# GpSimd reports a landed gather at the head of its pause instead of behind the next group's preparations

## The chip, the cores and the metric

The kernel runs on one core of a Trainium2 chip. The metric is the device time of one execution in microseconds (us), taken as the median of several runs. Alongside stands one profiled execution, from which all rows come.

## The reference, cut to what matters

The program is one graph layer on 6250 nodes of 256 features with 200,000 edges, sorted by destination. The input is layer-normalised. A graph attention step and a second, dense mixing step are added to it, and a mixture of experts with two experts per node follows. The change touches the attention step:

```python
Wh = (h @ W).reshape(N, HEADS, OUT_CH)
Wh_i = Wh[edge_row]
Wh_j = Wh[edge_col]
e = jnp.einsum('ehd,hd->eh', Wh_i, a_src) + jnp.einsum('ehd,hd->eh', Wh_j, a_dst)
e = jax.nn.leaky_relu(e, negative_slope=ALPHA)
e = jnp.exp(e - jnp.max(e, axis=0, keepdims=True))
e_sum = jax.ops.segment_sum(e, edge_row, num_segments=N)
alpha = e / (e_sum[edge_row] + 1e-15)
h_new = jax.ops.segment_sum(Wh_j * alpha[..., None], edge_row, num_segments=N)
```

(`src` is passed as `edge_row` and `dst` as `edge_col`.) The row `Wh[edge_col]` of every edge has to be fetched from a table in device memory.

## The kernel before

The kernel has three stages. The first normalises the input, projects it and writes a table of 260 numbers per node (the 256 of `Wh` and four attention terms), while VectorE sorts the edges. The second, the **edge stage**, goes through the sorted edges, and beside it works through the dense mixing step. The third adds everything up and runs the experts.

In the edge stage the 200,000 edges are cut into groups of 512 (`NGR` = 391 groups). A group is fetched by GpSimd with four indirect DMAs of 128 rows each (`U` = 4, line 886) into one of four buffers, `G[:, k.slot]`. VectorE, TensorE and ScalarE consume the groups in `STEPS` = 440 steps. There are more steps than groups because a group that spans two tiles of result rows is worked on twice. VectorE waits for a group on the semaphore `landed` (ahead of line 1557). When it has multiplied a group's rows with their weights (line 1567, `weigh`) it raises `gw_done`, which frees buffers.

GpSimd's program for group `k` is `gather(k)`. It goes group by group, four groups to a turn of a loop. Its parts are:

- a **register load** (line 877): from the fifth group on it reads from a table how many steps must be done before buffer `k.slot` is free;
- **`take_index(k + 1)`** (lines 871 and 872, through `alone` at lines 522 and 523): a wait that the buffer's last fetch has landed, and a copy of the next group's four index columns;
- the **wait for a free buffer** on `gw_done`;
- a wait that the own indices are copied (through `alone` again);
- **`report`** (lines 894 and 895): a wait that the fetch of group `k - 1` has landed, and an increment of `landed`. An even group does this ahead of its four DMAs, an odd one behind its third;
- the **four DMAs** (line 886).

GpSimd has two parts in the profile. What it computes and the DMAs whose descriptors it makes are rows of POOL. Register instructions, asserts and semaphore instructions run on its sequencer and are rows of POOLq. The pause that this document is about is the time in which an even group waits for the landing of the odd group ahead of it and issues nothing. The loop is

```python
with pool.Fori(1, NGR // 4) as i:
    for s in range(4):
        gather(At(i, s, 4))
```

SyncE's queue loads row numbers (`load_row`) and units of the dense mixing step beside it on queues of its own. The code of the functions that are touched:

Of the kernel before, what the change touches and what calls it, by code (L numbers as in the profile page):

```python
# [145 lines left out]
def _build(nc, t, ctx):  # L146
# [373 lines left out]
    def alone(engine, s, value):  # L520

        engine.wait_ge(s, value)
        engine.sem_inc(idle, 1)
# [226 lines left out]
    def _(pool):  # L750
# [118 lines left out]
        def take_index(k):  # L869
            if k.after(4):  # L870
                alone(pool, gathered[k.slot], 16 * U * k.lap)
            pool.tensor_copy(ixbuf[:, k.slot, :].bitcast(I32), col_step[:, bass.ds(k.n, 1), :].rearrange("p a u -> p (a u)")).then_inc(idx_ready, 1)

        def gather(k):

            if k.after(4):
                free = pool.value_load(first_step[0:1, bass.ds(k.n - 3, 1)], min_val=1, max_val=STEPS)
            if (k + 1).inside(NGR):
                take_index(k + 1)
            if k.after(4):  # L880
                pool.wait_ge(gw_done, free)
            alone(pool, idx_ready, k.n + 1)
            if k.slot % 2 == 0 and k.after(1):
                report(k + -1)
            for u in range(U):
                pool.indirect_dma_start(G[:, k.slot, u, :], None, table,  # L886
                                        bass.IndirectOffsetOnAxis(ap=ixbuf[:, k.slot, u:u + 1].bitcast(I32), axis=0)
                                        ).then_inc(gathered[k.slot], 16)
                if u == 2 and k.slot % 2 == 1:
                    report(k + -1)  # L890

        def report(k):

            pool.wait_ge(gathered[k.slot], 16 * U * (k.lap + 1))
            pool.sem_inc(landed, 1)  # L895

        take_index(At(0, 0, 4))
        for s in range(4):
            gather(At(0, s, 4))
# [3 lines that stand above are left out]
        for s in range(NGR % 4):  # L903
            gather(At(NGR // 4, s, 4))
# [1392 lines left out]
```

## Time and profile before

| what | us |
|---|---|
| median of 3 runs | 3824.69 (3819.59 to 3826.46) |
| the profiled execution | 3829.53 |
| its span, first to last instruction | 3827.8 |
| busy: TensorE / VectorE / GpSimd / ScalarE | 2908.0 / 2744.5 / 2174.6 / 1937.6 |
| first and last gather DMA (line 886) starts at | 520.6 and 3057.3 |

The span is that of the profiled execution, from its first to its last instruction, and 1.73 us lie around it. Busy times are sums over the whole span, and the three stages have different limits. So the stage of the change has to be read by itself.

### The profile page before, as it was taken

The page shows a single profiled execution, that of the slowest core. Times are in us where ns is not written, and L with a number is a line of the kernel's source. Part 1 is how long each engine was busy: PE and PEld are TensorE (multiplying, and loading weights), DVE is VectorE, ACT ScalarE, POOL GpSimd, SP SyncE. Part 2 cuts the span into 40 slices and gives each one's busy share as a digit, 9 for nine tenths or more (in the row PEclk, how much of TensorE's full clock was granted, in tenths as well). Part 3 has the DMA queues.
Part 4 walks back from the last instruction along what each step waited for, and adds up shares of the span by engine and source line. Part 5 has one row for each costly group of instructions (what it writes and reads, how often), then busy time and mean ns, then how long its engine had stood idle before and what let it go on. Part 6 is the DMA issues. An engine that isn't in the chain of part 4 may idle for free. (4 is left out here: it accounts for less than half of the span.)

```text
span 3827.8 us, 80191 instructions
## 1 busy us (share of the span) xinstructions
PE 2908.0 (76%) x17657; PEld 2065.8 (54%) x17657; DVE 2744.5 (72%) x6376; ACT 1937.6 (51%) x5742; POOL 2174.6 (57%) x2438
## 2 busy tenths in 40 slices
PE   3888637677777766668898889999885546888995
PEld 1434324444444444446776667777664335776994
DVE  8999987777777777778787878887875574545222
ACT  4877613333333333335565656665653314565773
POOL 5877746666666666666666666666666622323142
PEclk8888768888888888889999999999997778998997
DMA  2222234444444444444444444444444343445354
GB/s 63 100 99 93 83 97 122 122 132 121 120 132 119 124 128 122 120 129 118 114 119 117 118 117 118 118 120 121 116 116 104 96 157 117 133 128 162 100 176 121
DMA packets 326431, 452.92 MB, mean 118 GB/s; under 512 B 79020, under 2 KB 261482, under 8 KB 326052
## 3 DMA queue, kind: packets, MB, share of 16 engines
q0 software_dynamic: 85552, 236.37, 22.3%
q1 hardware_dynamic: 217896, 194.32, 17.7%
q10 hardware_dynamic: 22860, 20.83, 1.9%
q8 instruction: 48, 0.79, 0.1%
q14 instruction: 75, 0.61, 0.1%
HBM read 366.49 MB, written 84.82 MB: 118 GB/s over the span
## 5 line engine op out<-in xcount | busy, mean ns | idle before, releaser
L886 POOL DMA_INDIRECT room<-table,room x1564 | 1515.5, 969 | 939.3 <-DMA room<-table,room 520.3
L2048 PE MATMUL bank<-room 128*128 128x260 f32 x3520 | 1017.4, 440 | 422.9 <-DVE room L1567 313.4
L2048 PEld LDWEIGHTS bank<-room 128*128 128x128 f32 x3520 | 729.4, 218 | 564.4 <-issue 446.4
L1567 DVE TENSOR_TENSOR room<-room,bank 128x1024 f32<-128x1024 f32 x440 | 533.1, 1212 | 11.3 <-ACT bank L1109 9.4
L1109 ACT ACTIVATE bank<-room 128x16 f32<-128x16 f32 x440 | 81.8, 186 | 789.2 <-DVE room L1561 781.4
L1584 DVE TENSOR_TENSOR room<-bank,room 128x1024 f32<-128x1024 f32 x392 | 476.7, 1216 | 0.0
L1557 DVE TENSOR_REDUCE room<-bank 128x32 f32<-128x128 f32 x440 | 125.4, 285 | 372.9 <-POOLq L895 334.1
L1102 ACT ACTIVATE spare<-away,ones 128x512 bf16<-128x512 bf16 x440 | 317.6, 722 | 55.9 <-ACT away L1099 9.6
L1099 ACT ACTIVATE away<-spare,minus_p 128x512 bf16<-128x512 bf16 x440 | 313.8, 713 | 0.9 <-DMA spare<-rows_dram 0.8
L1886 DVE TENSOR_TENSOR planes<-bank,spare 128x256 f32<-128x256 f32 x119 | 50.5, 424 | 347.3 <-PE bank L2244 303.2
L2082 PE MATMUL bank<-ident,room 128*128 128x128 f32 x1764 | 254.5, 294 | 32.8 <-DVE room L1587 32.1
L1177 ACT ACTIVATE room<-bank 128x512 f32<-128x512 f32 (+1 forms) x588 | 244.0, 483 | 17.1 <-ACT room L1164 12.5
L2057 PE MATMUL bank<-room 128*33 128x512 f32 (+1 forms) x1568 | 248.3, 438 | 0.0
L2082 PEld LDWEIGHTS bank<-ident,room 128*128 128x128 f32 x1764 | 205.7, 149 | 78.6 <-issue 78.4
L1976 PE MATMUL bank<-room 128*128 128x264 f32 (+1 forms) x588 | 241.2, 548 | 7.7 <-ACT room L1010 7.6
L2232 PE MATMUL bank<-room 128*128 128x128 f32 x1904 | 236.8, 278 | 0.0
L1117 ACT ACTIVATE bank<-room 128x96 f32<-128x96 f32 x392 | 97.6, 249 | 273.3 <-DVE room L1587 269.2
L2244 PE MATMUL bank<-room 128*128 x952 | 226.9, 380 | 6.7 <-DVE planes L1886 5.2
L2232 PEld LDWEIGHTS bank<-room 128*128 128x128 f32 x1904 | 227.2, 195 | 0.1
L2093 PE MATMUL bank<-room,kvm 128*33 128x128 f32 x3136 | 219.7, 285 | 0.0
L1575 DVE TENSOR_TENSOR agg<-agg,bank 128x260 f32 x440 | 187.0, 425 | 39.4 <-issue 21.5
L958 POOL DMA_INDIRECT col_step<-y_dram,room x98 | 97.2, 992 | 201.9 <-issue 167.9
(321 smaller groups left out, 4920.6 us busy)
## 6 DMA issues: line engine op xcount, KB each, us to landing
spare<-rows_dram SPq DMA_DIRECT2D x440, 128.0 KB
room<-table,room POOLq DMA_INDIRECT x1564
kv_dram<-room SPq DMA_DIRECT2D x49, 324.0 KB, 2.2
room<-kv_dram SPq DMA_DIRECT2D x196, 81.0 KB
y_dram<-planes SPq DMA_DIRECT2D x119, 128.0 KB, 1.8
room<-xs_dram ACTq DMA_DIRECT2D x110, 128.0 KB, 2.2
q_dram<-room SPq DMA_DIRECT2D x49, 192.0 KB, 1.9
room<-q_dram SPq DMA_DIRECT2D x196, 48.0 KB
```

The costliest lines, as they stand in the source:

```text
L886: pool.indirect_dma_start(G[:, k.slot, u, :], None, table, bass.IndirectOffsetOnAxis(ap=ixbuf[:, k.slot, u:u + 1].bitcast(I32), axis=0)).t ...
L1099: o.mark(act.activation(away[:, s % 2, :], rows_b[:, s, :], ACT.Abs, bias=minus_p[:, 0:1]))
L1102: act.activation(OHT[:, s, :, :].rearrange("p u n -> p (u n)"), away[:, s % 2, :], ACT.Relu, scale=-1.0, bias=ones[:, 0:1]).then_inc(oht_d ...
L1177: act.activation(featT[:, s % 2, lo:lo + w, :].rearrange("p c n -> p (c n)"), pbank[3 + j][:, 0:w * P], ACT.Copy).then_inc(ft_copied, 1)
L1567: dve.tensor_tensor(Gw[:, h, :, 0:C].rearrange("p u (h d) -> p u h d", h=GH), G[:, bass.ds(slot, 1), :, 0:C].rearrange("p a u (h d) -> p ( ...
L1584: dve.tensor_tensor(f.rearrange("p h (d i) -> p h d i", i=MD), over(y, [[XD, 2], [0, h], [1, MD]]), over(x, [[XD, 2], [1, h], [1, MD]]), A ...
L1976: ins = pe.matmul(out, xnT[:, s, c, :], w[:, c, :], start=(c == 0), stop=(c == 1 and bias is None))
L2048: ins = pe.matmul(pbank[1 + h][:, 0:TW], OH[:, s, u, :], Gw[:, h, u, :], start=(u == 0), stop=(u == U - 1))
L2057: ins = pe.matmul(pbank[bnk][HEAD2 * hh:HEAD2 * hh + V1, 0:MAIN if bnk == 5 else HEAD2], v1, f, start=False, stop=False, skip_group_check= ...
L2082: ins = pe.transpose(pbank[3 + j][:, x * P:(x + 1) * P], src, ident[:])
L2232: ins = pe.matmul(pbank[4 + n % 2][:, c * P:(c + 1) * P], w1_t[:, n % 2, kc * HID + c * P:kc * HID + (c + 1) * P], xT_t[:, n % 2, kc, :], ...
L2244: ins = pe.matmul(pbank[6 + n % 2][:, 0:C], h_t[:, n % 2, c, :], w2[:, bass.ds(e, 1), c, :].rearrange("p a n -> p (a n)"), start=(c == 0), ...
```

## The change

In `gather(k)`, the call of `report(k - 1)` of the even groups moves from the place just ahead of the four DMAs to the head of the function, ahead of the register load, `take_index(k + 1)` and the wait for a free buffer. Odd groups are left as they are. No instruction is added or taken away.

```diff
         def gather(k):
 
+            if k.slot % 2 == 0 and k.after(1):
+                report(k + -1)
             if k.after(4):
                 free = pool.value_load(first_step[0:1, bass.ds(k.n - 3, 1)], min_val=1, max_val=STEPS)
             if (k + 1).inside(NGR):
                 take_index(k + 1)
             if k.after(4):
                 pool.wait_ge(gw_done, free)
             alone(pool, idx_ready, k.n + 1)
-            if k.slot % 2 == 0 and k.after(1):
-                report(k + -1)
             for u in range(U):
                 pool.indirect_dma_start(G[:, k.slot, u, :], None, table,
```

## Rows read from the trace of the kernel before

**Rows 1.** Busy time by stage: engine busy (x instructions), granted clock, DMA share, GB/s.
```profile
0.00:520.00 520.00, 346.39 (x916) 168.81 (x916) 492.68 (x487) 328.21 (x1425) 362.17 (x267) 0.82 0.24 85
520.00:1700.00 1180.00, 831.76 (x4266) 500.22 (x4267) 899.49 (x2271) 441.50 (x1236) 739.69 (x920) 0.85 0.47 124
1700.00:2900.00 1200.00, 1055.65 (x8483) 830.75 (x8481) 940.14 (x2388) 711.98 (x1964) 755.20 (x916) 0.95 0.45 118
3072.00:3828.00 756.00, 576.49 (x3627) 498.57 (x3626) 322.71 (x998) 404.37 (x978) 215.66 (x211) 0.89 0.44 138
```

**Rows 2.** Waits: engine, line, releaser; us in total, times, longest.
```profile
POOL room L886 <- DMA room<-table,room: 520.3, 227, 5.3
DVE room L1557 <- POOLq L895: 334.1, 160, 7.0
POOL room L886 <- DVE room L1567: 26.2, 40, 2.4
```

**Rows 3.** Timeline of GpSimd: start, duration, instruction, idle time before it and releaser.
```profile
1522.85 0.97 POOL L886 DMA_INDIRECT room<-table,room  x1 [2.48 <-DMA room<-table,room]
1524.13 0.95 POOL L886 DMA_INDIRECT room<-table,room  x1 [0.30 <-issue]
...
1526.63 0.95 POOL L886 DMA_INDIRECT room<-table,room  x1 [0.30 <-issue]
1527.58 0.19 POOL L872 COPY room<-col_step 128x4 int32 x1
1527.93 0.98 POOL L886 DMA_INDIRECT room<-table,room  x1 [0.16 <-issue]
...
1531.72 0.94 POOL L886 DMA_INDIRECT room<-table,room  x1 [0.30 <-issue]
1532.65 0.20 POOL L872 COPY room<-col_step 128x4 int32 x1
1535.29 0.97 POOL L886 DMA_INDIRECT room<-table,room  x1 [2.43 <-DMA room<-table,room]
```

**Rows 4.** Sequencer instructions, 1530 to 1535.5 us: ns min/median/max, first and last start.
```profile
L877 POOLq FUSED_REGOPS  x2: 57/104/152, 1530.6 to 1531.0; - x2
L877 POOLq TENSOR_LOAD <-tables x1: 286/286/286, 1530.7 to 1530.7; - x1
L877 POOLq SEQ_ASSERT  x1: 18/18/18, 1531.2 to 1531.2; - x1
L872 POOLq FUSED_REGOPS  x1: 55/55/55, 1531.3 to 1531.3; - x1
L523 POOLq EVENT_SEMAPHORE  x2: 17/30/43, 1531.2 to 1531.5; - x2
L895 POOLq EVENT_SEMAPHORE  x2: 17/17/17, 1530.0 to 1534.5; - x2
```

**Rows 5.** Register loads and reports of the whole run, by their lines.
```profile
L877 POOLq TENSOR_LOAD <-tables x387: 283/289/515, 546.1 to 3047.8; - x194
L895 POOLq EVENT_SEMAPHORE  x391: 17/17/17, 529.0 to 3060.0; - x196
```

**Rows 6.** A pause put down to VectorE: timeline, and reports and semaphores, 1852.8 to 1858.
```profile
1857.69 0.97 POOL L886 DMA_INDIRECT room<-table,room  x1 [2.35 <-DVE room L1567]
L895 POOLq EVENT_SEMAPHORE  x2: 17/17/17, 1853.3 to 1856.9; - x2
L523 POOLq EVENT_SEMAPHORE  x2: 17/30/42, 1854.9 to 1855.2; - x2
```

**Rows 7.** The stage's first gather: semaphore instruction, and the timeline, 519 to 521.
```profile
L523 POOLq EVENT_SEMAPHORE  x1: 17/17/17, 519.8 to 519.8; - x1
519.51 0.39 POOL L872 COPY room<-col_step 128x4 int32<-128x4 int32 x2 [1.75 <-DVE col_step L1481]
520.60 1.20 POOL L886 DMA_INDIRECT room<-table,room  x1 [0.70 <-POOL room L872]
```

**Rows 8.** VectorE's first instruction of a step, 520 to 1700, then 1700 to 2900.
```profile
L1557 DVE TENSOR_REDUCE room<-bank 128x32 f32<-128x128 f32 x206 | 58.4, 283 | 170.5 <-POOLq L895 161.0 <-PE bank L2036 6.7 <-issue 2.5
L1557 DVE TENSOR_REDUCE room<-bank 128x32 f32<-128x128 f32 x205 | 58.6, 286 | 133.6 <-POOLq L895 111.9 <-DVE room L1613 12.2 <-PE bank L2036 7.3
```

## Prediction

> **What bounds the kernel now.** I first split the span into its stages. The edge stage, 520 to about 3072 us, holds two thirds of the time. In it no engine is busy throughout: VectorE works 76% of the first part (899 of 1180 us) and 78% of the second, GpSimd 63% in both, and TensorE reaches 88% only in the second part, where the dense mixing step adds work [rows 1]. So shares don't tell what paces the stage, and the waits come next. VectorE waits 334.1 us for the report of line 895. GpSimd waits 520.3 us for its own gathers to land, and only 26.2 us for VectorE [rows 2]. The consumer waits for the producer, and the producer for its own transfers.
>
> The timeline of GpSimd shows the cycle. It handles two groups between pauses. From one pause's end to the next it goes from 1522.85 to 1535.29, 12.44 us: eight descriptor-making DMAs of about 0.95 us, ordinary gaps of 0.30 us, two short copies, and then a pause of 2.43 us [rows 3]. There is such a pause at every even group from the third on, 195 of them (groups 2, 4, ... 390, counting from zero). 520.3 us over 195 is 2.67 us each, so the ordinary pause of 2.4 us is nearly the mean one. The gathers run from the first DMA at 520.6 [rows 7] to the last report at 3060.0 [rows 5]: 2539 us, or 13.0 us for each of 195 pairs, against 12.44 for the undisturbed pair. So GpSimd's own cycle is about 96% of the stage's pace.
>
> What ends a pause? The index copy runs at 1532.65, the moment the last DMA ends. The report comes at 1534.5 and the next DMA starts at 1535.29, 0.8 us behind it [rows 3, 4]. Line 877, 872 and 523's instructions for that group lie at 1530.6 to 1531.5, while GpSimd still made descriptors [rows 4]. The sequencer had run ahead: everything that the change puts behind the landing was done three microseconds before the landing, under the DMAs.
>
> Is the free buffer ever last? Of the 40 waits put down to VectorE, most must be ordinary gaps of 0.3 us: n pauses of 2.3 us and 40 - n gaps of 0.3 give 26.2 at n = 7 [rows 2, 3]. In one of the seven, the pause to 1857.69, the last semaphore step ahead of the report is at 1855.2 and the report at 1856.9 [rows 6]. So there too the sequencer had passed the buffer's wait 1.7 us before the landing; VectorE's multiplication merely ended nearby. I take it that the landing ends every pause.
>
> **The change, part by part.** The report moves up past four things. It gains nothing where the landing is last: the report can't come before the landing, and it already comes with it. So VectorE gets its groups no earlier after a landing than now, and the 334.1 us it waits are not shortened.
>
> What the moved wait now holds back is all that stands behind it in the sequencer's order. An even group's load, index copy and semaphore steps can begin only at the landing, and the DMAs follow them. The trace shows that this wait does hold the sequencer: the odd group's report at 1530.0 waits for the even landing, and the first instruction of the next group's load comes at 1530.6, behind it [rows 4]. Step by step, from the run at 1530.6: two register operations (57 and 152 ns), the load (286), the assert (18), the register operation of the copy (55) and two semaphore instructions (17 and 43) [rows 4]. That is 0.63 us of durations, and 0.9 us from the first start (1530.6) to the last start (1531.5), since gaps lie between. To this comes one more gap, behind the report. 0.9 less 0.585 (the durations without the last) over six gaps is about 0.05. I take **0.95 us for each pause**.
>
> The 0.8 us from the last semaphore step to the DMA stay as they are, only they now follow line 523 in place of line 895. The copy itself (0.2 us) could add to this. The stage's first gather shows it does not: its copies run from 519.51 to 519.90, the semaphore step is at 519.8, and the DMA starts at 520.60, again 0.8 us behind that step [rows 7]. So the copy is hidden in the DMA's own start-up. Uncovered, it would cost 0.20 plus the gap of 0.16 behind a copy [rows 3], which makes 1.31 us the upper bound. The lower bound is 0.63, the durations with no gap.
>
> Register loads number 387, one for each group from the fifth on [rows 5]. The even ones among groups 4 to 390 are 194. Group 2 has a pause but no load, some 0.3 us, once. The sum is 194 x 0.95 + 0.3 = **185 us**; its bounds are 194 x 0.63 = 122 and 194 x 1.31 = 254.
>
> [...]
>
> What is late next? The four DMAs of an even group, its odd follower's, and with them both landings: the whole pair moves from 12.44 to 13.39 us. Odd groups' loads stay under the even group's DMAs, so they cost nothing. SyncE's queues are not passed by anything; the row loads follow VectorE's pace. Does other work cover the 0.95? Only where another engine already paces the stage. VectorE's wait on reports is 161.0 us in 520 to 1700 and 111.9 us in 1700 to 2900 [rows 8], so there is slack in both parts, and making GpSimd slower uses none of it. The pauses above 2.43 us (2.67 in the mean) speak of landings that are late among other traffic. A slower pace might give some of that back, at most 195 x 0.24 = 47 us; I count none.
>
> The third stage, 756 us, starts when the last step is done and is untouched. The profiled execution took 3829.53 us, 1.73 more than its span; with 185 it takes 4014. The median of the runs lies 4.84 below that execution, so I forecast **4009 us**, 4.8% slower.
>
> **The rivals.**
>
> *The second part is paced by others (0.08).* TensorE is busy 88% there and VectorE 78% [rows 1], and a free-buffer wait might hide in the longer pauses. If the dense part absorbed the whole cost, the 91 or so pauses of 1700 to 2900 (1200 us at 13.1) would give back 86 us: 3923. For it speaks the busy TensorE; against it, the report wait of 111.9 us there [rows 8], which a co-limiting consumer would not have.
>
> *The copy is not hidden (0.08).* Then a pause costs 1.31 us, and the time is 3825 + 254 = 4079. Rows 7 speak against it, though only with one case [rows 7].
>
> *The load runs ahead of the landing after all (0.03).* If the wait sat with a queued instruction and the sequencer read on past it, load and copy would still be done under the pause, and nothing would change: 3825. Against it stands the order of starts in the rows, report at 1530.0, load behind it [rows 4]. The Trainium skill's page Advanced Engine Details and Errata (Sequencer and Instruction Queues) says that engine instructions wait for semaphores in their queue while the sequencer can read on. By that rule the moved wait would be harmless if an engine instruction carried it; here the report is an instruction of the sequencer itself, and the load behind one such report did not start ahead of it [rows 4].
>
> *Faster (0.03).* If the buffer's wait did end pauses, reports are held up by it, and reporting first would let VectorE start a step earlier. All the time GpSimd lost to VectorE is 26.2 us [rows 2], so the best case is 3825 - 26 = 3799. It decides only from the point at which the buffer comes free more than 0.95 us behind the landing in most pauses; the pause of rows 6 has it 1.7 us ahead of it.
>
> **How the numbers follow.** The forecast has 0.78, with its own range from 3947 (0.63 a pause) to 4044 (1.13, half of the copy exposed). The range, 3945 to 4060, takes this in, part of the first rival (an absorption of half) and part of the second; no change, faster and the full prices of those two are left out, about 2 in 10. Three runs of this kernel lie within 0.18% of each other, so 0.2% is about what can be told from no change. Slower by more than that: 0.78 + 0.08 + 0.08 = 0.94. Within: 0.03. Faster: 0.03.
>
> **What the changed profile would show.** Right: in every even pause the report is followed by the load's register operations, then line 523, then the DMA, with some 1.7 us from report to DMA in place of 0.8. The pause is then near 3.4 us in place of 2.43 and an undisturbed pair 13.4 us. Line 886's waits on its own landings grow by about 185 us, VectorE's waits on line 895 grow by a similar sum, and the first and third stage keep their lengths. Wrong: loads that start ahead of the landing; a pause of 3.4 us but VectorE's waits unchanged and the stage hardly longer (others pace it); index copies that end just 0.16 us before the DMA (the copy is on the path); or pauses that shrink elsewhere because landings come sooner at the slower pace.

## The result, and the profile after

The change makes the kernel slower: 3993.62 us in the median of 8 runs against 3823.45 in 8 runs of the kernel before, a ratio of 1.0446 (95% interval 1.0435 to 1.0458), or 170 us. The profiled execution took 3992.51 us with a span of 3990.7, which is 163 us more than the span before. That profile of before lay 6 us above its median, and so the two differences are not the same.

The timeline of GpSimd after, through one undisturbed pair of groups (start, duration, instruction, idle time and releaser):

```profile
1539.28 0.97 POOL L886 DMA_INDIRECT room<-table,room  x1 [0.63 <-POOL room L872]
...
1544.00 0.19 POOL L872 COPY room<-col_step 128x4 int32 x1
1544.36 0.98 POOL L886 DMA_INDIRECT room<-table,room  x1 [0.16 <-issue]
...
1548.14 0.94 POOL L886 DMA_INDIRECT room<-table,room  x1 [0.30 <-issue]
1551.86 0.18 POOL L872 COPY room<-col_step 128x4 int32 x1 [2.78 <-DMA room<-table,room]
1552.66 0.97 POOL L886 DMA_INDIRECT room<-table,room  x1 [0.62 <-POOL room L872]
```

The pair takes 13.38 us, from 1539.28 to 1552.66, where it took 12.44 [rows 3]. Its eight DMAs are as they were. The index copy of the even group, which used to run the moment the last DMA ended, now runs at 1551.86, after the landing. The sequencer's instructions in that pause, again by their lines (the load is now line 879):

```profile
L895 POOLq EVENT_SEMAPHORE  x1: 17/17/17, 1550.9 to 1550.9; - x1
L879 POOLq FUSED_REGOPS  x2: 57/104/152, 1551.0 to 1551.4; - x2
L879 POOLq TENSOR_LOAD <-tables x1: 286/286/286, 1551.1 to 1551.1; - x1
L879 POOLq SEQ_ASSERT  x1: 18/18/18, 1551.6 to 1551.6; - x1
L872 POOLq FUSED_REGOPS  x1: 55/55/55, 1551.7 to 1551.7; - x1
L523 POOLq EVENT_SEMAPHORE  x2: 17/30/43, 1551.6 to 1551.9; - x2
```

The report comes at 1550.9, 1.8 us behind the end of the last DMA, as before. Then the whole run of [rows 4] follows it, one after another, and the DMA starts at 1552.66: 1.77 us from report to DMA where it was 0.8. The waits of the whole run, and the reports' first and last start:

```profile
POOL room L872 <- DMA room<-table,room: 566.5, 193, 4.6
POOL room L886 <- POOL room L872: 119.2, 191, 0.7
DVE room L1557 <- POOLq L895: 488.8, 185, 7.8
```

```profile
L895 POOLq EVENT_SEMAPHORE  x391: 17/17/17, 530.9 to 3226.3; - x196
```

The wait on the landings is now put down to the copy of line 872, and the DMAs wait for that copy: 685.7 us together, where line 886 waited 520.3 [rows 2]. VectorE waits 488.8 us for reports, 155 us more than before. The last report comes at 3226.3 instead of 3060.0 [rows 5], 166 us later; from there to the end of the span it is 764.4 us, against 767.8. So all of the loss lies in the edge stage.

The stage can be taken apart by adding up, over the 195 pauses of each trace, from the starts and ends of their instructions, the time from the last DMA's end to the report (the landing) and from the report to the next DMA. The second sum goes from 153.1 to 343.9 us, which is 190.8 more. The landings go from 407.8 to 386.5, which is 21.3 less. The pairs' DMAs with their gaps take 5.0 us less. That is 164.5 in all, against 164.3 by which the time from the first gather to the last report grew.

The prediction read what ends a pause from a few pauses; the traces show it for all 194 that have a register load. Before, the load starts at least 2.5 us ahead of the report, and line 523's last step at least 1.68 us ahead of it, so the buffer's wait never ended last. After, every load starts 0.08 to 0.17 us behind the report.

### The profile page after: what moved, and what is told of

It reads as the page before. It is cut to its first block and busy times, and to the rows that moved or that the text cites. A ratio compares the mean times of both kernels' runs of the same rounds, so it can differ in the third digit from the quotient of the medians.

```text
span 3990.7 us, 80191 instructions
## 1 busy us (share of the span) xinstructions
PE 2974.2 (75%) x17657; PEld 2105.7 (53%) x17657; DVE 2745.3 (69%) x6376; ACT 1942.7 (49%) x5742; POOL 2169.3 (54%) x2438
## 5 line engine op out<-in xcount | busy, mean ns | idle before, releaser
L2048 PE MATMUL bank<-room 128*128 128x260 f32 x3520 | 1041.6, 447 | 487.0 <-DVE room L1567 387.6
L2048 PEld LDWEIGHTS bank<-room 128*128 128x128 f32 x3520 | 745.3, 223 | 634.6 <-issue 510.2
L1557 DVE TENSOR_REDUCE room<-bank 128x32 f32<-128x128 f32 x440 | 125.7, 286 | 530.7 <-POOLq L895 488.8
L872 POOL COPY room<-col_step 128x4 int32 (+1 forms) x391 | 76.2, 195 | 572.4 <-DMA room<-table,room 566.5
L2082 PE MATMUL bank<-ident,room 128*128 128x128 f32 x1764 | 266.0, 302 | 31.7 <-DVE room L1587 31.4
L2082 PEld LDWEIGHTS bank<-ident,room 128*128 128x128 f32 x1764 | 215.9, 155 | 80.6 <-issue 80.3
L2093 PE MATMUL bank<-room,kvm 128*33 128x128 f32 x3136 | 235.7, 298 | 0.0
L2232 PEld LDWEIGHTS bank<-room 128*128 128x128 f32 x1904 | 228.4, 196 | 0.1
```

The lines of the kernel that those rows point to most:

```text
L2048: ins = pe.matmul(pbank[1 + h][:, 0:TW], OH[:, s, u, :], Gw[:, h, u, :], start=(u == 0), stop=(u == U - 1))
L2082: ins = pe.transpose(pbank[3 + j][:, x * P:(x + 1) * P], src, ident[:])
L2232: ins = pe.matmul(pbank[4 + n % 2][:, c * P:(c + 1) * P], w1_t[:, n % 2, kc * HID + c * P:kc * HID + (c + 1) * P], xT_t[:, n % 2, kc, :], ...
```

## The experiments

The theory was that the cost is the sequencer's time between the landing and the next DMAs, whatever fills it, because GpSimd's own cycle paces the stage. The rivals were that the order of the report and the buffer's wait matters by itself, that the index copy behind the landing is the cost, and that another engine shares the pace. Times are medians, each against runs of the kernel before that were made beside it. The sums over pauses come from one trace of each kernel.

**e1: the load stays ahead of the report.**

```diff
             if k.after(4):
                 free = pool.value_load(first_step[0:1, bass.ds(k.n - 3, 1)], min_val=1, max_val=STEPS)
+            if k.slot % 2 == 0 and k.after(1):
+                report(k + -1)
             if (k + 1).inside(NGR):
                 take_index(k + 1)
...
-            if k.slot % 2 == 0 and k.after(1):
-                report(k + -1)
```

> The report of an even group stands behind the register load and ahead of the index copy and the buffer's wait. Theory (the cost is the sequencer time between the report and the DMAs, whatever fills it, less a little that landings give back): the report is followed by one semaphore step, the copy's register operation and another semaphore step, some 0.30 us where the full change has 0.98; 194 x 0.30 = 58 us, of which about 8 come back: 50 us slower than before, report to DMA about 1.09 us. Rival (the index copy behind the landing is the cost, the load is covered): nearly all of the full change's 170 us stays, 140 to 170 slower.

Measured: 3881.68 us against 3820.74, 61 us slower (ratio 1.0157, 1.0140 to 1.0174), 11 more than expected. A pause of it (timeline, then report and semaphore steps):

```profile
1504.79 0.18 POOL L872 COPY room<-col_step 128x4 int32 x1 [2.14 <-DMA room<-table,room]
1505.60 0.97 POOL L886 DMA_INDIRECT room<-table,room  x1 [0.62 <-POOL room L872]
...
L895 POOLq EVENT_SEMAPHORE  x1: 17/17/17, 1504.5 to 1504.5; - x1
L523 POOLq EVENT_SEMAPHORE  x2: 17/30/43, 1504.6 to 1504.8; - x2
```

The copy still runs behind the landing, and yet 109 of the 170 us are gone with the load. The DMA again starts 0.8 us behind the last step of line 523 and 0.62 behind the copy. So the copy's run is hidden, and the rival that it is the cost falls. From report to DMA it is 1.13 us in the mean, where 1.09 was expected.

**e2: load and copy stay ahead of the report**, which moves past the buffer's wait alone.

```diff
             if (k + 1).inside(NGR):
                 take_index(k + 1)
+            if k.slot % 2 == 0 and k.after(1):
+                report(k + -1)
             if k.after(4):
                 pool.wait_ge(gw_done, free)
             alone(pool, idx_ready, k.n + 1)
-            if k.slot % 2 == 0 and k.after(1):
-                report(k + -1)
```

> The report stands behind the load and the index copy and ahead of the buffer's wait and the wait for the own indices. Theory of the sequencer time: one semaphore step of some 0.08 us is left behind the landing, 194 x 0.08 = 16 us, 10 to 16 slower. Rival (reporting ahead of the buffer's wait costs or gains something of its own, because that wait sometimes ends last): a result outside 0 to 30 us slower; a gain if VectorE is let on earlier, up to 26 us.

Measured: 3845.37 us against 3820.74, 25 us slower (1.0064, 1.0047 to 1.0081). That is more than the 10 to 16 expected and within the rival's 30. One step of line 523 is left behind the landing:

```profile
L895 POOLq EVENT_SEMAPHORE  x1: 17/17/17, 1477.0 to 1477.0; - x1
L523 POOLq EVENT_SEMAPHORE  x1: 43/43/43, 1477.1 to 1477.1; - x1
```

It costs 0.12 us a pause in the mean (report to DMA 0.906 us, before 0.785), not 0.08; 194 x 0.12 is 23 us. Reporting ahead of the buffer's wait bought nothing.

**e3: nothing moved, a second load behind the report.**

```diff
             if k.slot % 2 == 0 and k.after(1):
                 report(k + -1)
+            if k.slot % 2 == 0 and k.after(4):
+                pool.value_load(first_step[0:1, bass.ds(k.n - 3, 1)], min_val=1, max_val=STEPS)
```

> The order of before, with a second, unused register load behind the report of every even group; nothing is moved. Theory of the sequencer time: the load's register operations, load and assert take about 0.62 us with their gaps, 194 x 0.62 = 120 us, of which some 15 come back: 105 us slower, report to DMA about 1.40 us. Rival (the order of report and buffer's wait is what costs, not time on the sequencer): no change within 10 us, as the order is that of before.

Measured: 3920.43 us against 3820.74, 100 us slower (1.0260, 1.0243 to 1.0277). One pause (report, load and assert, then the next DMA on the timeline; the report is now line 897 and the second load line 886):

```profile
L897 POOLq EVENT_SEMAPHORE  x1: 17/17/17, 1515.6 to 1515.6; - x1
L886 POOLq TENSOR_LOAD <-tables x1: 287/287/287, 1515.6 to 1515.6; - x1
L886 POOLq SEQ_ASSERT  x1: 18/18/18, 1516.1 to 1516.1; - x1
...
1516.90 0.97 POOL L888 DMA_INDIRECT room<-table,room  x1 [2.99 <-issue]
```

The order is that of before, and the load alone, behind the landing, makes it slower: 1.39 us from report to DMA in the mean. So time on the sequencer is enough to cause the loss, and e2 shows that the order of the waits adds nothing that can be seen.

The four kernels lie nearly on one line, added time behind the landing a pause against the loss: 0.12 us and 25, 0.34 and 61, 0.61 and 100, 0.98 and 170. Each time the loss is 160 to 210 times the added time, for 194 such pauses.

**e4: no pause at all.** Even groups report behind their third DMA too.

```diff
-            if k.slot % 2 == 0 and k.after(1):
-                report(k + -1)
...
-                if u == 2 and k.slot % 2 == 1:
+                if u == 2 and k.after(1):
                     report(k + -1)
```

> Even groups report as odd ones do, behind their third DMA, so that GpSimd no longer stops at a landing. Theory (GpSimd's own cycle paces the stage, and the pause is 2.4 us of each pair's 12.44): the cycle can shrink to some 10.1 us for a pair, until VectorE's steps pace it (440 steps of about 4.9 to 5.3 us are 2150 to 2330 us against 2539 now): 200 to 350 us faster than before, and the buffer's wait now ends last in many groups. Rival (the pause only passes on a limit of the transfers): landings come later by what the pause was, 50 us faster at the most.

Measured: 3503.21 us against 3820.74, 318 us **faster** (0.9169, 0.9154 to 0.9185), and 12% less than the changed kernel. The timeline across two group boundaries, and the waits:

```profile
1501.95 0.95 POOL L884 DMA_INDIRECT room<-table,room  x1 [0.30 <-issue]
1502.90 0.19 POOL L872 COPY room<-col_step 128x4 int32 x1
1503.26 0.98 POOL L884 DMA_INDIRECT room<-table,room  x1 [0.16 <-issue]
...
1507.98 0.20 POOL L872 COPY room<-col_step 128x4 int32 x1
1508.34 0.97 POOL L884 DMA_INDIRECT room<-table,room  x1 [0.16 <-issue]
```

```profile
POOL room L884 <- DVE room L1565: 168.7, 85, 10.9
DVE room L1555 <- POOLq L893: 34.3, 25, 2.6
```

The boundaries shown have no pause any longer, and a group takes 5.08 us (1503.26 to 1508.34). Over the whole run GpSimd waits 31.0 us for its gathers to land, where it was 520.3 [rows 2]. The roles have changed: GpSimd now waits 168.7 us for VectorE's multiplication (line 1565 here), and VectorE only 34.3 us for reports. That GpSimd's pause paced the stage is shown by taking it away.

**e5: one DMA in the pause.** Even groups report behind their first DMA, odd ones behind their third.

```diff
-            if k.slot % 2 == 0 and k.after(1):
-                report(k + -1)
...
-                if u == 2 and k.slot % 2 == 1:
+                if u == (0 if k.slot % 2 == 0 else 2) and k.after(1):
                     report(k + -1)
```

> Even groups report behind their first DMA, odd ones behind their third as before. Theory of the sequencer time: one DMA with its gap (0.97 + 0.30 us) moves out of the chain behind the landing into the pause, so a pair takes about 11.2 us in place of 12.44; 195 x 1.27 = 248 us, less what VectorE's steps then take over: 200 to 250 us faster than before, and slower than the kernel without a pause. Rival (any DMA in flight makes the landing later by as much): within 50 us of before.

Measured: 3608.51 us against 3827.62, 219 us faster (0.9429, 0.9414 to 0.9445). It lies between before and e4, as expected of a pause cut by one DMA:

```profile
POOL room L884 <- DMA room<-table,room: 298.9, 213, 4.6
```

From the end of the odd group's last DMA to the report it is 2.17 us in the mean, with the next DMA already issued, where it was 2.09. So a DMA issued into the pause doesn't push the landing back by its own length.

**e6 and e7: fewer row loads.** What brought back the 21 us of earlier landings? In both kernels the load of row numbers goes to 8 partitions only, so that the attention terms of the others are left out. (The rest of the edit, which sets those partitions to a constant once ahead of the stage, is not shown.)

```diff
-            sp.dma_start(rows_b[:, k.slot, :], rows_dram[bass.ds(k.n, 1), :].rearrange("a n -> (a n)").partition_broadcast(P)).then_inc(row_in[k.slot], 16)
+            sp.dma_start(rows_b[0:8, k.slot, :], rows_dram[bass.ds(k.n, 1), :].rearrange("a n -> (a n)").partition_broadcast(8)).then_inc(row_in[k.slot], 16)
```

> The kernel before, with the row-number load of each step cut from 128 partitions to 8 (the other partitions hold a constant that matches no row, so the attention terms are wrong there; part of the data is left out). Theory (late landings come from sharing the transfer engines with these loads, and their fewer collisions are what the change gave back): the landing comes 1.87 us behind the last DMA in nearly every pause where the mean is 2.09; 195 x 0.22 = 43 us faster than before. Rival (late landings are the gathers' own, by their addresses): no change within 10 us.

> The changed kernel with the same cut of the row-number loads (same part left out). Theory (as above): nothing is left to give back, so it is 194 x 0.98 = 190 us slower than the kernel before with the same cut, where the full kernels differ by 170; about 150 slower than the kernel before as it was. Rival (the 20 us come back elsewhere, as in the third stage): the difference stays 170.

Measured: e6 3790.51 us against 3827.62, 37 us faster (0.9911, 0.9894 to 0.9928); e7 3967.23 us (1.0369, 1.0351 to 1.0386). The wait for the landing, first in e6 and then in e7:

```profile
POOL room L886 <- DMA room<-table,room: 478.2, 201, 3.3
```

```profile
POOL room L872 <- DMA room<-table,room: 537.6, 192, 3.2
```

In e6 the landings add up to 364.1 us over the pauses, where the full kernel has 407.8, and the longest wait falls from 5.3 us [rows 2] to 3.3. Of the 195 landings, 51 come more than 2.2 us behind the last DMA in the trace of before, and one does in e6. So nearly all of the late landings are the row loads' doing. After the change 26 are late, and one in e7. Between e6 and e7 the landings differ by 3.6 us (364.1 and 360.5) where the full kernels differ by 21.3. That carries the theory for this part: what the change gave back at its landings, it gave back through these loads. Why a slower GpSimd meets fewer of them is not shown; e1, e2 and e3 have 37, 29 and 32 late landings, which doesn't follow their losses.

The theory is not borne out for the whole time. The difference of the medians is 177 us, between the 190 of the theory and the 170 of the rival. The step from 0.8 to 1.77 us is again 190.8 us in sum, so that some 14 us still come back without the loads, where some 21 did with them (190.8 less 170). Of the 14, 3.6 are the landings and 8.3 lie in the pairs' DMAs and the gaps between them, for which no experiment was made.

## Why the prediction held, and where its terms were off

- **The landing ends every pause, so nothing is gained.** Held, and for every pause of the trace, where the prediction had argued it from one. In the undisturbed pauses shown the report comes 1.8 us behind the last DMA, before and after, and e2, which moves the report past the buffer's wait alone, gained nothing. The rival that ends faster fails with it.
- **The sequencer is held by the wait, and the load can't run ahead.** Held: the load of 1551.1 starts behind the report of 1550.9, every other even group's load does the same, and e3 shows the load's price without any move. The rival of no change falls. The rule of the Trainium skill that lets the sequencer read on behind a waiting engine instruction (Advanced Engine Details and Errata, Sequencer and Instruction Queues) does not apply to a report that is itself a sequencer instruction; here the load never started ahead of such a report.
- **0.95 us a pause.** A little too small. The measured sum is 190.8 us over 194 pauses, 0.98. The run from the report to line 523's last step takes 0.96 us in the median pause, as forecast. The rest is the 0.8 us that the forecast left as they are: the DMA starts 0.81 us behind the start of that step, where it started 0.78 behind the report's, because the step takes 43 ns and the report 17.
- **The copy is hidden in the DMA's start-up.** Held: from the end of the sequencer's last step to the DMA it is 0.76 us in the median pause, after (with the copy between) as in e2 (without). The DMA starts 0.62 us behind the copy, and e1, which keeps the copy behind the landing, loses 61 us in place of 170. The rival of 4079 us falls.
- **Nothing comes back.** This step failed: a term of the sum was put at nothing. The prediction saw that late landings might be relieved, bounded it at 47 us and counted none. In the traces landings gave back 21.3 us, and the pairs' DMAs with their gaps 5.0. That is why the span grew by 163 us and not by 185. (The trace of before lies 6 us above its median, so these parts are known to some microseconds.) By the medians, which grew by 170 us, some 21 us of the sequencer's 190.8 came back. That the forecast lies only 15 us off is partly luck: its pauses were too short by some 6 us in sum, which hid part of the missing term.
- **No other engine paces the second part.** Held. Up to 1700 us of the trace of before (groups 2 to 184) the pairs grew by 0.90 us each, and from there to group 368 by 0.81. So nearly the whole cost was paid in the dense part too, where the rival had 86 us absorbed. Most of the difference is landings again: earlier ones gave back 6.6 us in the first stretch and 13.6 in the second. VectorE's waits for reports grew by 155 us. In e4 the pace does change hands, but only below the pace of before.

## What to carry to other kernels

When an engine's sequencer stops at a wait, what stands ahead of the wait in its program is free as long as it ends before the wait does, and what stands behind it is paid at every turn, here nearly in full because GpSimd's cycle paced the stage. So in such a loop the wait that ends last belongs late, behind every load, copy and wait that is already satisfied, and better still behind some of the next work's transfers if a buffer is free for them. Here the early report cost 170 us, and the report behind the third DMA gained 318. Before a wait is moved, look up at which time each instruction around it starts; reading that the sequencer had done the load three microseconds before the landing gave this forecast nearly whole.

## What the runs showed of the hardware

- An indirect DMA on an idle GpSimd started 0.76 us behind the end of the sequencer's last instruction (the median pause of before, after, e2 and e7; 0.74 in e3, behind an assert), but followed its forerunner by 0.30 us when queued. A short copy dispatched in between was done within that start-up: the 0.76 us are the same with it (after) and without it (before, e2).
- A register load with its bookkeeping (two register operations, the load of 0.29 us, the assert) costs 0.61 us when exposed (e3), twice the load's own duration.
- The same 17657 matmuls of TensorE were busy for 2908.0 us before, 2974.2 after and 2735.4 in e4, at a mean granted clock of 0.879, 0.859 and 0.932 of full speed (stretches at 2.4 and at 1.2 GHz together). With the slower gather TensorE's own work took longer too. The traces don't show that this set the time: GpSimd's pauses account for the loss without it.
